# LSTM with conditioned attention: smaller first loads of x, and a rearranged last part

### What is the reference?

```python
# layer 0: an LSTM over the tokens, h0 = cond, c0 = 0
x_proj = x @ Wx + b
h_bar = x_proj[:, t] + prev_h @ Wh             # for each token t in turn
i, f, o = sigmoid(h_bar[:, 0:256]), sigmoid(h_bar[:, 256:512]), sigmoid(h_bar[:, 512:768])
g = tanh(h_bar[:, 768:1024])
next_c = f * prev_c + i * g
next_h = o * tanh(next_c)
x = x + hs
# layer 1: causal attention, 16 heads of 16 columns, one more key and value from cond
q, k, v = split(x @ c_attn_w + c_attn_b, 3)
k = concat([cond @ uk_w.T + uk_b, k]); v = concat([cond @ uv_w.T + uv_b, v])
attn = softmax(where(kj <= qi + 1, q @ k.T / 4, -10000) + mask)
x = x + ((attn @ v) @ c_proj_w + c_proj_b)
```

### Which lines change?

- The load of x for the tokens 16 to 191 is cut in two: 16 to 63 first, then the bias, then 64 to 191. The first chunk of products waits for the first piece alone; the second chunk for the other piece and the row selectors (`pick`).
- In the last part, body -1 projects queries ahead of keys, and queries and keys have semaphores of their own. The banks of the first tile's scores are used in another order.
- The bias of queries (and their mask row) is no longer a matmul in the last part: ScalarE adds it in the copy, as the bias operand of Identity.
- The rows of x for the residual are no longer transposed and added to the output bias in body -1. The first tile of each sequence adds them in its output product, by two matmuls with the identity.
- The first sequence's last 128 rows are stored as soon as its four tiles have been added.

```diff
+            sp.dma_start(xT[:, :, STEPS:XCH, :], x_t[:, :, STEPS:XCH, :]).then_inc(loaded_chunk, 16)
             sp.dma_start(bx, b_x.partition_broadcast(P)).then_inc(loaded_bias, 16)
-            sp.dma_start(xT[:, :, STEPS:MORE_X, :], x_t[:, :, STEPS:MORE_X, :]).then_inc(loaded_x, 16)   # was ahead of bx
+            sp.dma_start(xT[:, :, XCH:MORE_X, :], x_t[:, :, XCH:MORE_X, :]).then_inc(loaded_x, 16)
...
-            sp.wait_ge(out_added, BODIES + 1)
             for b in range(BATCH):
+                sp.wait_ge(out_added, TILES * (b + 1) + 1)
                 sp.dma_start(out[b, SEQ - BLOCK:, :], ...)
...
                             if n == 0 and i == 0:
+                                pe.wait_ge(loaded_chunk, 16)
+                            if n == 0 and i == PIECES:
                                 pe.wait_ge(loaded_x, 16 * 2)
...
-            banks = [*gp, *S, *gp] if m == 0 else gp * QUADS
+            banks = [*S, *gp, *S[:2]] if m == 0 else gp * QUADS
...
                 def project(which, bank, ready):
                     for k in range(KT):
-                        mm(bank[:, 0:BLOCK], Wqk[...], X[...], start=k == 0, stop=False)
-                    mm(bank[:, 0:BLOCK], Bqk[...], ones_mask[...], start=False, stop=True).then_inc(ready, 1)
+                        last = mm(bank[:, 0:BLOCK], Wqk[...], X[...], start=k == 0, stop=k == KT - 1 and not which)
+                    if which:
+                        last = mm(bank[:, 0:BLOCK], Bqk[...], ones_mask[...], start=False, stop=True)
+                    last.then_inc(ready, 1)
...
                 def output_product(of, count):
                     pe.wait_ge(OT_made, count)
-                    mm(gp_o[:, 0:D], OT[:, :], Wp[:, of % TILES, :], start=True, stop=True).then_inc(out_proj, 1)
+                    first = of >= 0 and of % TILES == 0
+                    last = mm(gp_o[:, 0:D], OT[:, :], Wp[:, of % TILES, :], start=True, stop=not first, ...)
+                    if first:
+                        for k in range(KT):
+                            last = mm(gp_o[:, k * P:(k + 1) * P], X[:, k, of // TILES, :], ident[:, :], start=False, stop=True, ...)
+                    last.then_inc(out_proj, 1)
...
+                    project(0, gp[0], q_proj)
                     project(1, gp[1], k_proj)
-                    project(0, gp[0], q_proj)
-                    for b in range(BATCH):
-                        for k in range(KT):
-                            lo = b * D + k * P
-                            last = nc.tensor.transpose(misc[:, lo:lo + P], X[:, k, b, :], ident[:, :])
-                    last.then_inc(rows_proj, 1)
-                    warm(gp_o, 4)
-                    pe.wait_ge(qk_taken, 1)
+                    warm(gp_o, 2)
+                    pe.wait_ge(q_taken, 1)
+                    pe.wait_ge(exp_done[1], QUADS * LATE)
                     for_max(0)
-                    pe.wait_ge(exp_done[1], QUADS * LATE)
                     for_max(2)
-                    for_max(4)
-                    pe.wait_ge(rows_taken, 1)
                     image_scores_of_next()
                     image_value()
+                    pe.wait_ge(k_taken, 1)
+                    for_max(4)
                     values(tile, gp_o, range(CHUNK), total)
                     for_max(6)
                     own_values()
                     values(tile, gp_o, range(CHUNK, total), total).then_inc(pv_sums, 1)
                     pe.wait_ge(last_max, 3)
-                    warm(S[0], 4)
+                    warm(S[2], 4)
                     maxima_to_rows()
...
-                    nc.scalar.activation(q_r[:, :], gp[0][:, 0:BLOCK], ACT.Copy, scale=SCALE)
-                    nc.scalar.activation(qT[:, :], gp[0][:, 0:BLOCK], ACT.Copy, scale=SCALE).then_inc(qk_taken, 1)
+                    bias = b_q[:, m % TILES:m % TILES + 1]
+                    nc.scalar.activation(q_r[:, :], gp[0][:, 0:BLOCK], ACT.Identity, bias=bias, scale=SCALE)
+                    nc.scalar.activation(qT[:, :], gp[0][:, 0:BLOCK], ACT.Identity, bias=bias, scale=SCALE).then_inc(q_taken, 1)
...
-                    dve.wait_ge(rows_proj, 1)
-                    dve.wait_ge(out_stored[(PHASES - 1) % 2], 16 * BATCH * ((PHASES - 1) // 2))
-                    v.tensor_tensor(rows_out[:, :, :], misc[:, :]..., bp[:, :]..., ALU.add).then_inc(rows_taken, 1)
                     maxima(0, 1)
...
+                    base = bp[:, :] if of >= 0 and of % TILES == 0 else o
+                    v.tensor_tensor(o, base, gp_o[:, 0:D], ALU.add).then_inc(out_added, 1)
```

More of the change, by code:

```diff
@@ L58, with lstm_attention @@
 SCALE = HDIM ** -0.5
-def lstm_attention(nc, x_t, wx, wh, b_x, h0, w_qk, b_qk, w_v, b_v, w_p, b_p, w_uk, w_uv, b_u,
+def lstm_attention(nc, x_t, wx, wh, b_x, h0, w_qk, b_qk, w_v, b_v, w_p, b_p, w_uk, w_uv, b_u, b_q_in,
                    mask, ident_in, pick_in, sel_in, tri_in, tri_t_in, head_col, out):
@@ L116, in lstm_attention @@
         b_img = sb("b_img", [P, 2, TILES])
+        b_q = sb("b_q", [P, TILES])
         VIMG_T = sb("VIMG_T", [P, BODIES, QUADS])
@@ L148, in sems @@
             return [sem(name) for name in text.split()]
-        loaded_row, loaded_cond, loaded_first, loaded_bias, loaded_x, loaded, ones_set = sems(
-            "loaded_row loaded_cond loaded_first loaded_bias loaded_x loaded ones_set")
+        loaded_row, loaded_cond, loaded_first, loaded_chunk, loaded_bias, loaded_x, loaded, ones_set = sems(
+            "loaded_row loaded_cond loaded_first loaded_chunk loaded_bias loaded_x loaded ones_set")
         loaded_wx, loaded_wh = [[sem(f"{name}{k}") for k in range(KT)] for name in ("loaded_wx", "loaded_wh")]
@@ L164, in lstm_attention @@
             "max0_done max_done mt_done max_ready q_ready")
[L166 to L170, removed]
+        q_proj, k_proj, v_proj, img_proj, img_scores, max_rows, pv_sums, den_cols, out_proj = sems(
+            "q_proj k_proj v_proj img_proj img_scores max_rows pv_sums den_cols out_proj")
+        q_taken, k_taken, v_taken, img_exp, pv_taken = sems("q_taken k_taken v_taken img_exp pv_taken")
+        img_taken, q_made, rec_made, OT_made, out_added = sems(
+            "img_taken q_made rec_made OT_made out_added")
         o_ready, o_done = sems("o_ready o_done")
@@ L181, in lstm_attention @@
                 (tri[:], tri_in), (tri_t[:], tri_t_in), (headc[:], head_col), (Wuk, w_uk), (Wuv, w_uv),
-                (b_img[:], b_u), (Wqk[:], w_qk), (Bqk[:], b_qk), (Wv[:], w_v), (Bv[:], b_v), (Wp[:], w_p),
+                (b_img[:], b_u), (b_q[:], b_q_in), (Wqk[:], w_qk), (Bqk[:], b_qk), (Wv[:], w_v), (Bv[:], b_v), (Wp[:], w_p),
                 (bp[:, :], b_p.partition_broadcast(P)), (ones_mask[1:2, :, :], mask)]
@@ L626, in project @@
                     for k in range(KT):
-                        mm(bank[:, 0:BLOCK], Wqk[:, m % TILES, which, k, :], X[:, k, m // TILES, :], start=k == 0, stop=False)
-                    mm(bank[:, 0:BLOCK], Bqk[:, m % TILES, which, :], ones_mask[:, m // TILES, block_keys],
-                       start=False, stop=True).then_inc(ready, 1)
+                        last = mm(bank[:, 0:BLOCK], Wqk[:, m % TILES, which, k, :], X[:, k, m // TILES, :], start=k == 0,
+                                  stop=k == KT - 1 and not which)
+                    if which:
+                        last = mm(bank[:, 0:BLOCK], Bqk[:, m % TILES, which, :], ones_mask[:, m // TILES, block_keys],
+                                  start=False, stop=True)
+                    last.then_inc(ready, 1)
                 def for_max(u):
@@ L650, in output_product @@
                     pe.wait_ge(OT_made, count)
-                    mm(gp_o[:, 0:D], OT[:, :], Wp[:, of % TILES, :], start=True, stop=True).then_inc(out_proj, 1)
+                    first = of >= 0 and of % TILES == 0
+                    last = mm(gp_o[:, 0:D], OT[:, :], Wp[:, of % TILES, :], start=True, stop=not first, skip_group_check=True)
+                    if first:
+                        for k in range(KT):
+                            last = mm(gp_o[:, k * P:(k + 1) * P], X[:, k, of // TILES, :], ident[:, :], start=False, stop=True,
+                                      skip_group_check=True)
+                    last.then_inc(out_proj, 1)
                 def warm(bank, count):
@@ L722, in last_body @@
                 if front:
-                    pe.wait_ge(qk_taken, m + 1)
+                    pe.wait_ge(q_taken, m + 1)
+                    pe.wait_ge(k_taken, m + 1)
                     for_max(0)
@@ L846, in take_k @@
                     nc.scalar.activation(k_r[:, m, SEQ - BLOCK:], gp[1][:, 0:BLOCK], ACT.Copy)
-                    nc.scalar.activation(kv_all[:, m, SEQ - BLOCK:SEQ], gp[1][:, 0:BLOCK], ACT.Copy)
+                    nc.scalar.activation(kv_all[:, m, SEQ - BLOCK:SEQ], gp[1][:, 0:BLOCK], ACT.Copy).then_inc(k_taken, 1)
                 def take_q():
@@ L875, in last_body @@
                         exp(1, j)
+                    take_q()
```

(12 more changed lines are left out.)

### What does the profiler show before the change?

One profiled execution on the slowest core, in us unless ns is written; L12 is line 12 of the kernel. 1 busy time (PEld: TensorE's weight loads), 2 busy tenths in 40 slices (PEclk: granted clock), 3 DMA queues, 4 the chain that ended last, 5 costly groups with the idle time before them and its releaser, 6 DMA issues.

```text
span 2244.9 us, 138893 instructions
## 1 busy us (share of the span) xinstructions
PE 2003.8 (89%) x59528; PEld 1570.3 (70%) x59528; DVE 1656.9 (74%) x14473; ACT 1021.0 (45%) x4956; POOL 2.0 (0%) x5
## 2 busy tenths in 40 slices
PE   7888888888888888889898988999899999999998
PEld 5556667666767777777777777777777777777776
DVE  6777767777777777777777777777777877887855
ACT  3333344444444444444444444454455455455544
POOL 0000000000000000000000000000000000000000
PEclk9999999999999999999999999999999999999999
DMA  4010000000000000000000000000000000000000
GB/s 151 32 51 32 32 23 13 4 4 13 9 13 4 13 8 4 13 4 13 9 13 4 4 13 9 14 4 10 8 9 14 5 13 9 4 4 4 4 6 7
DMA packets 10518, 33.97 MB, mean 15 GB/s; under 512 B 1829, under 2 KB 4773, under 8 KB 9769
## 3 DMA queue, kind: packets, MB, share of 16 engines
q1 hardware_dynamic: 9480, 25.05, 3.1%
q10 hardware_dynamic: 418, 0.04, 0.0%
HBM read 15.64 MB, written 9.44 MB: 11 GB/s over the span
## 4 chain that ended last, share of the span: by engine, by line
PE 59%; DVE 30%; ACT 7%; issue 3%; DMA 0%; SPq 0%
PE gates_ps L317 35%; DVE gates_t L951 13%; ACT tanh_oc L787 6%; DVE state L953 5%; DVE h_ring L959 5%; DVE products L941 5%; PE gates_o_ps L326 4%; PE misc_ps L538 3%; PE scores_ps L387 3%; PE scores_ps L373 2%; PE misc_ps L539 2%; PE misc_ps L415 2%; PE misc_ps L595 2%; PE misc_ps L596 1%; DVE state L941 1%
## 5 line engine op out<-in xcount | busy, mean ns | idle before, releaser
L317 PE MATMUL gates_ps<-Wh,h_ring 128*2 128x96 f32 (+1 forms) x32768 | 876.3, 248 | 226.8 <-DVE h_ring L959 214.1
L317 PEld LDWEIGHTS gates_ps<-Wh,h_ring 128*2 128x2 f32 (+1 forms) x32768 | 642.9, 97 | 427.4 <-DVE h_ring L959 393.9
L779 ACT ACTIVATE state<-gates_t 128x6 f32<-128x6 f32 x2048 | 387.0, 213 | 957.4 <-DVE gates_t L951 957.3
L951 DVE STREAM_TRANSPOSE gates_t<-gates_ps 128x96 f32<-128x96 f32 x2048 | 460.0, 263 | 408.0 <-PE gates_ps L317 400.1
L787 ACT ACTIVATE tanh_oc<-state 128x4 f32<-128x4 f32 x2048 | 381.7, 205 | 161.7 <-DVE state L941 161.7
L941 DVE CUSTOM_DVE_ANT_1 products<-state 128x4 f32<-128x4 f32 x4096 | 423.8, 159 | 0.0
L326 PE MATMUL gates_o_ps<-Wh,h_ring 128*2 128x64 f32 (+3 forms) x16384 | 417.2, 219 | 0.8 <-issue 0.8
L959 DVE SCALAR_TENSOR_TENSOR h_ring<-tanh_oc 128x2 f32<-128x2 f32 x2048 | 329.7, 161 | 113.4
L941 DVE DVE_READ_ACCUMULATOR2_ANT state<- 128x1 f32 x4096 | 337.9, 83 | 0.0
L326 PEld LDWEIGHTS gates_o_ps<-Wh,h_ring 128*2 128x2 f32 (+3 forms) x16384 | 319.8, 98 | 1.0 <-issue 1.0
L953 DVE STREAM_TRANSPOSE state<-gates_o_ps 128x64 f32<-128x64 f32 x1024 | 256.2, 250 | 1.3 <-PE gates_o_ps L326 1.0
(11 more groups left out here) (145 smaller groups left out, 1398.0 us busy)
## 6 DMA issues: line engine op xcount, KB each, us to landing
gate_inputs<-PT SPq DMA_DIRECT2D x14, 512.0 KB, 2.9
xp_st<-gate_inputs SPq DMA_DIRECT2D x14, 512.0 KB, 3.5
out<-out_rows SPq DMA_DIRECT2D x16, 128.0 KB, 1.9
xT<-x_t SPq DMA_DIRECT2D x1, 1664.0 KB
kv_all<-wx SPq DMA_DIRECT2D x2, 512.0 KB, 4.8
Wh<-wh SPq DMA_DIRECT2D x2, 512.0 KB, 6.7
Wqk<-w_qk SPq DMA_DIRECT2D x1, 1024.0 KB
kv_all<-b_x SPq DMA_DIRECT2D x1, 512.0 KB, 10.1
```

The source lines that it names most:

```text
L317: last = mm(gp[b][LANES * j:LANES * j + BATCH * (st + 1), 0:IFG], lhsT, rhs[:, at:at + IFG], start=start, stop=stop, skip_group_check=True ...
L779: nc.scalar.activation(gates[:, b, :, 0:O_AT].rearrange("p r g -> p g r"), Tsb[b][:, :].rearrange("p (g r) -> p g r", g=O_AT)[:, :, BATCH ...
L951: v.transpose(Tsb[b][:, :], gp[b][:, 0:IFG]).then_inc(ifg_done[b], 1)
```

### What were the times without the change?

| what | value |
|---|---|
| runs | 2244.2, 2249.81, 2253.0 us; median 2249.81 us |
| profiled execution: its time, its span | 2246.67 us, 2244.9 us |
| granted TensorE clock, mean | 0.997 of full speed |
| busy: TensorE, VectorE, ScalarE | 2003.8, 1656.9, 1021.0 us |
| end of the last recurrent step | about 2132 us |

### What was expected?

Only three short stretches were taken to change; the recurrent steps filling nearly all the span keep their instructions. Gains of 2.4 + 1.3 + 2.9 - 1.2 + 0.4 = 5.8 us gave 2244 us, 2238 to 2249 with 8 chances in 10.

### What happened to the run time?

New time over old: 0.9967, so close to no change.

Measured side by side, the changed kernel took 2241.13 us in the median of 5 runs (2239.17 to 2247.46), the kernel before 2250.12 us (2244.2 to 2253.0). The ratio is 0.9967, 95% interval 0.9952 to 0.9983: faster by 7.4 us (3.8 to 10.8 us).

A forecast was written before the change was run, and what follows sets the result against it.

The forecast's parts named there:

- Start: Before the first x-products: TensorE's 1.98 us idle time goes, plus 0.4 us less lost time behind it; 2.4 us gained.
- The 0.4 us: Start: less lost time in the x-products after the pause, which had taken 1.22 us; 0.4 us gained.
- First body: Last part: queries first, no transposes, no 0.69 us VectorE addition, so scores begin at about 2135.3; 1.3 us gained.
- Seven later bodies: Last part: the queries' bias product, about 0.41 us net each, moves from TensorE into a running ScalarE operation; 2.9 us gained.
- Rows in two output products: Two later bodies: rows come as two products more, 0.64 us, on the path to the next scores; 1.2 us lost.
- Stores: End of the kernel: two stores, issued in 0.81 us, become one; 0.4 us gained.
- The rival, another function table for Identity: ScalarE, eight tiles: two table loads of 1.28 us each, 20.5 us in all, 2264 us; slower by over 0.5%: chance 0.03.

### Why was the prediction right in the total, and not in its parts?

**Main cause.** The kernel is 7.4 us faster (3.8 to 10.8) mainly because TensorE no longer multiplies the bias of queries in the last part: that is 4.7 us, 0.61 us in each of seven bodies and 0.46 us in the first. (A body is the work between the projections of one tile of the attention and those of the next.) With the bias product alone put back the kernel was at a ratio of 0.9989 to the kernel before, against 0.9966 with it gone, and its bodies were 12.16 us instead of 11.56 us. The last part as a whole is 6.1 us shorter at equal clock (113.23 us less a body's 1.64 us at the reduced clock, against 105.51 us): 1.3 us in its first body, 4.3 us in the next seven, 0.5 us at the end.

The forecast was 2244 us by a sum of -5.8 us; measured were 2241.1 us, and -7.4 us by the ratio. That the sum is close is in part luck, because its errors cancel: the traces give 0.8 us for the start, where 2.4 us were forecast, 1.3 for 1.3, 4.3 for 2.9, nothing for -1.2 and 0.5 for 0.4, in all 6.9 us. The recurrence between has 1,024 steps; the forecast's 2,048 counts the two writes of the hidden state in each.

- **Start, 2.4 us forecast: the step that failed.** The forecast took away TensorE's wait of 1.98 us ahead of the first x-products and added 0.4 us for less lost time behind it. The wait did go: step 1 took 2.05 us instead of 5.04 us in the first profile. But the end of step 15 came only 0.8 us earlier on the mean, and with the old start put back alone the kernel stayed at a ratio of 0.9968, against 0.9966. The forecast missed the next wait behind the one removed. In the middle of steps 2 and 4 TensorE stands without waiting for a semaphore ("issue" in the views), and the page of the kernel before already has one such wait, of 0.8 us:

| profile | wait in step 2, us | wait in step 4, us | TensorE goes on in step 4 at, us | end of step 15, us |
|---|---|---|---|---|
| kernel before | none | 0.83 | 23.91 | 47.95 |
| old start, new last part | none | 1.25 | 23.98 | 48.00 |
| changed kernel | 0.59 | 1.65 | 23.01 | 48.08 |
| changed kernel, second profile | none | 1.32 | 22.24 | 46.28 |
| changed, bias product put back | 1.75 | 0.71 | 23.21 | 47.24 |
| changed, later loads spread | none | none | | 44.11 |

  What TensorE waits for there are its own instructions. They come by DMA in packets of 16 KB: 465 packets, 7.62 MB, which is 64 bytes for each of its 119,024 matmuls and weight loads, or 256 of them to a packet. The waits stand at only two places, the same ones in every profile that has such a wait and 256 of these instructions apart, and in all seven cases TensorE goes on 1.3 or 1.4 us after such a packet has ended. Between 9 and 24 us the loads of x, weights and masks kept 99% of the DMA engines' time, and the packet for step 4 started 4.1 us after TensorE had gone on in step 2. With these loads spread over the first 16 steps it started 0.65 us after TensorE had passed the same place, TensorE did not stand at all, and step 15 ended at 44.11 us. So a TensorE that runs ahead waits longer for its instructions: 2.0 us on the mean of the three profiles with the new start and its loads at once, against 1.0 us in the two with the old one. The Trainium skill (Advanced Engine Details and Errata, ISA Cache) says that a line of the instruction cache holds 16 KB, 256 instructions. The size of the packets and the distance of the two places agree.

  The 0.4 us was read from a product that ran at 1.2 GHz (1.22 us, against 0.70 us at 2.4 GHz in the changed kernel). The smaller loads did not take the reduced clock away: each of the six profiles has a stretch at 1.2 GHz between 11 and 27 us. In the first profile of the changed kernel it only came later, and made step 5 1.0 us longer.
- **First body, 1.3 us forecast: 1.30 us measured, but in good part by another path, so the match is luck.** The forecast gave the gain to queries copied ahead of keys, to the transposes that go, and to VectorE's addition of rows. In the kernel before, neither the copies nor the addition held up the first scores, which start at 2136.64 us: ScalarE had copied the queries by 2135.72 us and VectorE had added the rows by 2136.55 us. TensorE's own sequence held them up:

```profile
2135.17 0.65 PE L695 MATMUL misc_ps<-ident,x 128*128 128x128 f32 x4
...
2135.45 0.27 ACT L854 ACTIVATE qT<-gates_ps 128x128 f32<-128x128 f32 x1
...
2135.66 1.06 PE L656 MATMUL gates_o_ps<-tri,ident 128*128 128x128 f32 x8
```

  L695 are the transposes of rows. L656 are the products of `warm`, whose results are not used; the change cut them from four calls to two, which the forecast left out. From the start of the exponentials to the first scores it took 3.50 us before and 2.21 us after the change. With the bias product of queries put back alone it took 2.68 us:

```profile
2131.53 1.64 ACT L851 ACTIVATE PT<-scores_ps 128x384 f32<-128x384 f32 x4 [1.05 <-PE scores_ps L395]
...
2133.56 0.71 PE L670 MATMUL gates_o_ps<-tri,ident 128*128 128x128 f32 x4
...
2134.21 0.51 PE L647 MATMUL scores_ps<-k_rounded,q_rounded 32*128 32x512 f32 x4
```

  So 0.47 us are the bias product. By these rows 0.49 us are the transposes (2135.66 less 2135.17), and 0.33 us the two calls of `warm` (2136.64 less 2135.66, against 2134.21 less 2133.56). In the changed kernel the copies of the queries do come last. They took 0.39 and 0.40 us, where the forecast had under 0.3 us. No run changed the order of queries and keys alone.
- **Seven later bodies, 2.9 us forecast: 4.3 us measured.** The mechanism was right and the size too small. The forecast took 0.41 us, the time from the bias product's start to the next start; a body lost 0.61 us, since the products on both sides of it also followed faster, by 0.09 and 0.10 us. The bias product has 2 rows, yet its two weight loads took 0.29 us, and two of 128 rows 0.30 us, all of 128 columns. The Trainium skill (TensorE: Matmul & The Clock Gate, LDWEIGHTS) says that a weight load takes its time from the columns and not from the contracted rows; these loads agree.
- **Rows in two output products, 1.2 us back forecast: nothing measured.** (Two of the forecast's 0.64 us are 1.28 us.) The bodies with these products took 11.56 us, like the others. The forecast read the wait of the next scores as one for the sum of output rows, because that was the releaser named. Body 1, with the products, in the kernel with the old start and the new last part:

```profile
2155.28 2.07 ACT L849 ACTIVATE PT<-scores_ps 128x512 f32<-128x512 f32 x4 [0.68 <-PE scores_ps L388]
...
2156.07 0.61 PE L661 MATMUL gates_o_ps<-ident,x 128*128 128x128 f32 x4
...
2157.45 1.01 PEld L388 LDWEIGHTS scores_ps<-q_max,kv_all 32*128 32x128 f32 x32 [0.35 <-DVE out_rows L1077]
```

  Body 2 of the same kernel, without them:

```profile
2166.84 2.07 ACT L849 ACTIVATE PT<-scores_ps 128x512 f32<-128x512 f32 x4 [0.68 <-PE scores_ps L388]
...
2169.01 1.01 PEld L388 LDWEIGHTS scores_ps<-q_max,kv_all 32*128 32x128 f32 x32 [0.42 <-DVE out_rows L1077]
```

  TensorE waits there for the exponentials too. In both bodies the weight load of the scores comes 2.17 us after the start of four exponentials that last 2.07 us, whatever TensorE did between, so they came last and not the sum that the view names. In the kernel before it is the same (2160.70 us, with the exponentials from 2158.53 us). The two products fill time in which the loading of weights stood idle, and 0.35 us of that is still left.
- **Stores, 0.4 us forecast: 0.5 us measured.** The second of the two stores landed 2.18 us after the first was issued; the single one lands 1.69 us after its issue.
- **The rival, another function table for Identity, did not occur.** ScalarE loads one table in the whole execution, as before. The Trainium skill (ScalarE: Activation LUTs, Table sets) says that cheap functions like identity are in every set; the single load agrees.

What stays open: from the end of step 15 to step 1023, four profiles with the new last part took 2082.7 to 2083.0 us, and the one of the kernel before 2083.7 us. A single trace of before does not tell this from scatter.

### What carries over to other kernels?

A wait that is removed early in a kernel pays only if the next thing is there: look at what else the DMA engines carry, instructions among it, and hold back loads that are needed only later. A small bias product on an engine that sets the pace cost more than its own start-to-start time (0.61 us against 0.42 us). The bias operand on ScalarE, which had slack in the later bodies, took it over for 0.09 us a copy (0.37 us instead of 0.28 us). Before a term is counted on the path, compare all the conditions of the wait, not only the releaser that is named, and look for what the engine itself does up to that point.

### What did the runs show of the hardware?

- **TensorE's granted clock made two executions of one kernel differ by nearly as much as the change is worth.** The first profile of the changed kernel had five short stretches at 1.2 GHz in the recurrence, 5.7 us in all, and the second had none: spans of 2245.7 us (clock 0.993) and 2237.7 us (0.997), with the other steps behind the start alike to 0.1 us. Ahead of each stretch TensorE ran the same steps as in the second profile, with the same waits of 0.2 to 0.6 us. A body of the last part at the reduced clock took 13.18 us instead of 11.55 us.
- **The fetch of instructions stopped TensorE for 0.6 to 1.7 us at a time** while loads kept 99% or more of the DMA engines' time (9 to 24 us). It shows as idle time released by "issue" in the middle of a run of equal matmuls, at places 256 of TensorE's instructions apart. All such waits of over half a microsecond lay in the start, among the bulk loads.
